# Operands of later head groups loaded in pieces, and the FFN's steps written out in one order

## The edit

A later group's queries and keys are loaded by four pieces (six transfers of 64 KB per block of queries or of keys, 48 in all) in place of 12 transfers of 256 KB. Group 1 is loaded right after the first turn's maxima in place of after the second's. Groups 2 and 3 are loaded piece by piece during the last turn of the group two before, each piece when the last `exp` matmul that reads those keys has run, in place of after that group's last product with V. QA is laid out by block, and the maxima of a turn go in two transfers in place of four, for which mparts is laid out by half. The string of the attention's steps stays as it is. The steps behind it are written anew: the FFN of all four blocks stands in the list now, the order of the tail's steps is another, the split of the weights for step 3 comes ahead of that of the down weights, and TensorE's wait for all readers of the scores' banks before the second block is gone.

```diff
     "eeeaeeexaeeeyeeeaeeeaeeeeeeaeeeneeeaoaaa")
 
-LAST_STEPS = (
-    "nwwuwwuqwuwduwdxwudywudoudqudxy")
-W_STEPS = [0, 1, 2, "down", 3, 4, 5, 6, 7]
+FFN_ROUND = "ududruudd" + "ud" * 4
+LAST_STEPS = "wwqnuwuwxuwyuwduwdouwduwdqdudx" + "udyudruudd" + "ud" * 4 + 2 * FFN_ROUND + "ddr"
+W_STEPS = [0, 1, 2, 3, "down", 4, 5, 6, 7]
 
...
     exps = [("exp",) + u + (h,) for u in UNIT_LIST for h in range(HG)]
     units, preps, splits = list(UNIT_LIST), list(range(PREP_ROUNDS)), list(W_STEPS)
-    ups, downs = list(range(IC)), list(range(IC))
+    ups, downs = ([(f, k) for f in range(BLOCKS) for k in range(IC)] for _ in range(2))
+    outs = list(range(BLOCKS))
     steps = []
...
             steps.append(("wsplit", splits.pop(0)))
         elif c == "u":
-            steps.append(("ug", ups.pop(0)))
+            steps.append(("ug",) + ups.pop(0))
         elif c == "d":
-            steps.append(("down", downs.pop(0)))
+            steps.append(("down",) + downs.pop(0))
+        elif c == "r":
+            steps.append(("out", outs.pop(0)))
     return steps
...
         pmax = sb("pmax", [P, 2, TPB, HG, NSLOT], f32)
         negmax = sb("negmax", [P, 2, TPB * HG], f32)
-        mparts = sb("mparts", [P, 2, HG, MROWS, TPB], f32r)
+        mparts = sb("mparts", [P, 2, 2, MROWS, PAIRS, TPB], f32r)
         mrows = sb("mrows", [MROWS * HG * TPB, 2, P], f32r)
         recip = sb("recip", [P, 2, TPB * HG], f32)
 
         a_ops = area(2 * 2 * PAIRS * SEQ * 4)
-        QA, _ = put("QA", [P, 2, PAIRS, SEQ], f32r, a_ops)
+        QA, _ = put("QA", [P, 2, BLOCKS, PAIRS, BW], f32r, a_ops)
         KA, _ = put("KA", [P, 2, PAIRS, SEQ], f32r, a_ops + 2 * PAIRS * SEQ * 4)
...
         v_proj, v_ready = sem("v_proj"), sem("v_ready")
         ops0_in = [sem(f"ops0_in{b}") for b in range(BLOCKS)]
-        ops_in, ones_ready, ones_in = sem("ops_in"), sem("ones_ready"), sem("ones_in")
+        ops_in = [sem(f"ops_in{b}") for b in range(BLOCKS)]
+        Q_PIECE = [[0], [1, 2], [], [3]]
+        PIECE = [16 * 2 * SLOTS * (1 + len(q)) for q in Q_PIECE]
+        ones_ready, ones_in = sem("ones_ready"), sem("ones_in")
         wa_hi = sem("wa_hi")
...
             sp.dma_start(wd_raw, W_down.rearrange("(c o) i -> o c i", o=P)).then_inc(wffn_in, 16)
 
-            def load_ops(g, toks, signal, slots=range(SLOTS)):
+            def load_q(g, b, signal, slots=range(SLOTS)):
 
                 for i in slots:
-                    for w, dst, part in ((0, QA, Q_SLOTS[i]), (1, KA, K_SLOTS[i])):
-                        src = scr[w, part, g * HG * DH:(g + 1) * HG * DH, toks]\
-                            .rearrange("(p m d) n -> m d p n", m=2, d=DH)
-                        for m in range(2):
-                            at = m * HALF + i * DH
-                            sp.dma_start(dst[at:at + DH, g % 2, :, toks].bitcast(f32), src[m]).then_inc(signal, 16)
+                    src = scr[0, Q_SLOTS[i], g * HG * DH:(g + 1) * HG * DH, b * BW:(b + 1) * BW]\
+                        .rearrange("(p m d) n -> m d p n", m=2, d=DH)
+                    for m in range(2):
+                        at = m * HALF + i * DH
+                        sp.dma_start(QA[at:at + DH, g % 2, b, :, :].bitcast(f32), src[m]).then_inc(signal, 16)
+
+            def load_k(g, b, signal, slots=range(SLOTS)):
+
+                toks = slice(b * BW, (b + 1) * BW)
+                for i in slots:
+                    src = scr[1, K_SLOTS[i], g * HG * DH:(g + 1) * HG * DH, toks]\
+                        .rearrange("(p m d) n -> m d p n", m=2, d=DH)
+                    for m in range(2):
+                        at = m * HALF + i * DH
+                        sp.dma_start(KA[at:at + DH, g % 2, :, toks].bitcast(f32), src[m]).then_inc(signal, 16)
 
...
                         if i < 4 * b + 4:
                             sp.wait_ge(scr_out[i], 16 * len(QK_ROUNDS[:4 * b + 4][i::PARTS]))
-                load_ops(0, slice(b * BW, (b + 1) * BW), ops0_in[b], slots)
+                load_q(0, b, ops0_in[b], slots)
+                load_k(0, b, ops0_in[b], slots)
+
+            def load_piece(g, b):
+
+                for c in Q_PIECE[b]:
+                    load_q(g, c, ops_in[b])
+                load_k(g, b, ops_in[b])
 
...
                     n = TURN_NO[g, b]
                     sp.wait_ge(mrows_ready, n + 1)
-                    for h in range(HG):
-                        at = h % 2 * HALF + ROWS
-                        dst = QA[at:at + MROWS, g % 2, h // 2, b * BW:(b + 1) * BW]\
-                            .rearrange("m (t q) -> m t q", t=TPB)
-                        sp.dma_start(dst.bitcast(f32), mrows[h * MROWS * TPB:(h + 1) * MROWS * TPB, n % 2, :]
-                                     .bitcast(f32)).then_inc(mrows_in[n % 2], 16)
-                    if (g, b) == (0, 1):
-                        load_ops(1, slice(0, SEQ), ops_in)
-                elif s[0] == "avout" and s[2] == BLOCKS - 1 and s[1] < GROUPS - 1:
-                    g = s[1]
-                    sp.wait_ge(av_done, (g + 1) * GROUP_UNITS)
+                    for m in range(2):
+                        at = m * HALF + ROWS
+                        dst = QA[at:at + MROWS, g % 2, b, :, :].rearrange("m p (t q) -> m (p t) q", t=TPB)
+                        half = slice(m * MROWS * PAIRS * TPB, (m + 1) * MROWS * PAIRS * TPB)
+                        sp.dma_start(dst.bitcast(f32), mrows[half, n % 2, :].bitcast(f32))\
+                          .then_inc(mrows_in[n % 2], 16)
+                    if n == 0:
+                        for k in range(BLOCKS):
+                            load_piece(1, k)
+                elif s[0] == "exp" and s[2] == BLOCKS - 1 and s[3] % TPB == TPB - 1 and s[4] == HG - 1:
+                    g, k = s[1], s[3] // TPB
                     if g + 2 < GROUPS:
-                        sp.wait_ge(ops_in, (g + 1) * (16 * 4 * SLOTS))
-                        load_ops(g + 2, slice(0, SEQ), ops_in)
-                    elif g == GROUPS - 2:
+                        sp.wait_ge(t_filled, T_NO[s] + 1)
+                        sp.wait_ge(ops_in[k], (g + 1) * PIECE[k])
+                        load_piece(g + 2, k)
+                    elif g == GROUPS - 2 and k == BLOCKS - 1:
+                        sp.wait_ge(t_filled, T_NO[s] + 1)
                         sp.dma_start(X1[:, :, :], x_t).then_inc(xre_in, 16)
...
                     pool.wait_ge(s_filled, S_NO[("rowmaxT",) + TURNS[n - 2]] + 1)
                 k = n % 2
-                part = [mparts[:, k, :, m, :] for m in range(MROWS)]
-                whole = negmax[:, k, :].rearrange("p (h t) -> p h t", h=HG)
+                part = [mparts[:, k, :, m, :, :] for m in range(MROWS)]
+                whole = negmax[:, k, :].rearrange("p (a m t) -> p m a t", m=2, t=TPB)
                 link(nc.gpsimd.tensor_copy(part[0], whole))
...
                 dve.wait_ge(s_filled, S_NO[s] + 1)
                 if n >= 2:
-                    dve.wait_ge(mrows_in[n % 2], n // 2 * (16 * HG))
+                    dve.wait_ge(mrows_in[n % 2], n // 2 * (16 * 2))
                 nc.vector.tensor_copy(mrows[:, n % 2, :],
...
                     weights_lo(s[1])
                 elif s[0] == "ug":
-                    ffn_chunk(0, s[1])
+                    ffn_chunk(*s[1:])
+                elif s[0] == "out":
+                    ffn_out(s[1])
                 elif s[0] == "rowmax":
...
                     if i == 0:
                         pe.wait_ge(swapped_in, 16 * 4)
-                elif k == 0 and (g, i) == (TURNS[g * BLOCKS][0], TURNS[g * BLOCKS][1] * TPB):
-                    pe.wait_ge(ops_in, g * (16 * 4 * SLOTS))
+                elif k == 0 and i % TPB == 0:
+                    for c in range(i // TPB + 1):
+                        pe.wait_ge(ops_in[c], g * PIECE[c])
                 bank = s_bank(s)
                 at = slice(m * HALF, m * HALF + ROWS)
                 for n, h in enumerate(heads):
                     last = nc.tensor.matmul(bank[:, n * width:(n + 1) * width],
-                                            QA[at, g % 2, h // 2, i * P:(i + 1) * P],
+                                            QA[at, g % 2, i // TPB, h // 2, i % TPB * P:(i % TPB + 1) * P],
                                             KA[at, g % 2, h // 2, k0:k0 + width],
...
                 if j + h == 0:
                     n = TURN_NO[g, b]
-                    pe.wait_ge(mrows_in[n % 2], (n // 2 + 1) * (16 * HG))
+                    pe.wait_ge(mrows_in[n % 2], (n // 2 + 1) * (16 * 2))
                 at = slice(h % 2 * HALF, h % 2 * HALF + ROWS + MROWS)
                 nc.tensor.matmul(psT[:, T_NO[s] % TRING, off:BW],
                                  KA[at, g % 2, h // 2, j * P:(j + 1) * P],
-                                 QA[at, g % 2, h // 2, b * BW + off:(b + 1) * BW],
+                                 QA[at, g % 2, b, h // 2, off:BW],
                                  start=True, stop=True).then_inc(t_filled, 1)
...
```

(42 more changed lines are left out.)

## The computation

```python
x = L0_attn_X                                    # (1, 2048, 256)
# attention sublayer, on _layernorm(x)
Xn = (X - mu) * rsqrt(var + 1e-5) * ln_g + ln_b
Q, K, V = (split_heads(Xn @ W + b) for each of q, k, v)      # 16 heads of 16
scores = einsum('bhqd,bhkd->bhqk', Q, K) / sqrt(16), causal
x = x + (softmax(scores) @ V, heads joined) @ Wo + bo
# FFN sublayer, on _layernorm(x)
h = fwht(x * SU_ug) / 64                         # Walsh-Hadamard transform
up   = h @ W_up.T   * (Wscale_ug[:1024] * 64)
gate = h @ W_gate.T * (Wscale_ug[1024:] * 64)
x = x + (fwht(silu(gate) * up * SU_dp) / 64) @ W_down.T * (Wscale_dp * 64)
```

## Where the time went without the edit

| | |
|---|---|
| Time, median of 3 | 673.75 us (673.45 to 674.13) |
| Profiled execution: own time, span | 669.84 us, 668.1 us |
| TensorE busy, whole span | 621.2 us (93%) |
| VectorE, ScalarE, GpSimd busy | 480.7, 399.2, 103.5 us |
| Mean granted clock of TensorE | 0.95 of full speed |
| Stretch 160 to 260 us: TensorE, VectorE, ScalarE busy | 93.90, 86.56, 73.66 us |
| Transfers QA and KA from the scratch, 256 KB each | 18 + 18, 12.7 and 16.3 us to landing |
| The same, 64 KB each (first group) | 24 + 24, 3.6 and 3.0 us to landing |
| SyncE: one issue of such a load | about 0.42 us, one each 0.46 us |
| SyncE: four issues of maxima for one turn | 2.58 us |
| SyncE: issues of maxima of the first two turns | from 69.88 us, the last of the second turn's until 92.98 us |
| VectorE writes the first turn's mrows at | 63.5 us |
| TensorE transposes the second turn's maxima at | 89.8 us |
| TensorE's first `exp` matmul of the second turn | 95.23 us |
| SyncE: loads of group 2 issued, then four of maxima | 202.6 to 208.0 us, then from 210.99 us |
| SyncE: loads of group 3 issued, then four of maxima | 305.0 to 312.1 us, then from 312.84 us |
| Transfers while group 2's loads run (212 to 228 us) | 115 to 127 GB/s at a DMA share of about 1.0 |

### Its profile

How to read it: one execution, slowest core, us unless ns; L and a number is a source line. 1 busy time by engine, 2 the same in 40 slices (tenths; PEclk the granted TensorE clock), 3 DMA queues, 4 the chain that set the end, 5 groups by cost and what they waited for, 6 DMA issues and landing times.

```text
span 668.1 us, 11148 instructions
## 1 busy us (share of the span) xinstructions
PE 621.2 (93%) x4253; PEld 373.7 (56%) x4257; DVE 480.7 (72%) x900; ACT 399.2 (60%) x817; POOL 103.5 (15%) x155
## 2 busy tenths in 40 slices
PE   1999699999999699999799999999998897999997
PEld 1887244446445244445344445454547786888886
DVE  5878499899999679999779999885225663434333
ACT  3553366476878467878577788887775432332331
POOL 4204251501011101012101011031241000000000
PEclk9999699699999879999979899999989897999999
DMA  6988139100008700007700004000000000000000
GB/s 205 317 281 252 37 56 125 13 1 3 2 2 106 85 1 2 2 2 96 96 1 2 1 1 144 2 2 1 2 1 0 1 1 0 32 1 32 0 32 32
DMA packets 19661, 33.02 MB, mean 49 GB/s; under 512 B 2276, under 2 KB 12552, under 8 KB 18440
## 3 DMA queue, kind: packets, MB, share of 16 engines
q1 hardware_dynamic: 19608, 32.30, 22.0%
HBM read 21.32 MB, written 10.49 MB: 48 GB/s over the span
## 4 chain that ended last, share of the span: by engine, by line
PE 74%; DVE 11%; DMA 7%; SPq 3%; ACT 3%; issue 2%; DVEq 0%; POOL 0%; ACTq 0%
PE psA L1118 17%; PE psT L1102 15%; PE psT L984 13%; PE psS L1079 9%; DVE pmax L807 7%; PE psS L984 6%; DMA QA<-mrows 6%; PE psA L1153 3%; PE psS L1153 3%; PE psS L1087 2%; SPq L411 1%; PE psS L1127 1%; PE psT L1033 1%; PE psS L1183 1%; ACT PR L697 1%
## 5 line engine op out<-in xcount | busy, mean ns | idle before, releaser
L807 DVE TENSOR_REDUCE pmax<-psS 128x1 f32<-128x512 f32 (+3 forms) x576 | 338.9, 654 | 44.2 <-PE psS L1087 28.9
L697 ACT ACTIVATE PR<-psT 128x512 f32<-128x512 f32 (+3 forms) x640 | 294.3, 543 | 96.2 <-PE psT L1102 93.4
L1102 PE MATMUL psT<-QA,KA 50*128 50x512 f32 (+3 forms) x640 | 207.3, 441 | 16.9 <-DMA QA<-mrows 15.5
L1079 PE MATMUL psS<-KA,QA 48*128 48x512 f32 (+3 forms) x640 | 188.2, 421 | 0.4 <-DVE V L795 0.2
L1102 PEld LDWEIGHTS psT<-QA,KA 50*128 50x128 f32 x640 | 102.3, 193 | 112.6 <-ACT PR L697 86.7
L1118 PE MATMUL psA<-PR,VG 128*32 128x512 f32 (+3 forms) x1280 | 152.7, 557 | 0.0
L1079 PEld LDWEIGHTS psS<-KA,QA 48*128 48x128 f32 x640 | 96.9, 193 | 57.1 <-DVE pmax L807 42.8
L576 POOL TENSOR_SCALAR_AFFINE_SELECT PR<-PR 128x512 f32<-128x512 f32 x64 | 40.5, 635 | 144.6 <-ACT PR L697 144.3
L666 ACT ACTIVATE sg<-psT,cols 128x512 f32<-128x512 f32 x32 | 22.0, 689 | 67.3 <-PE psT L984 39.1
L1118 PEld LDWEIGHTS psA<-PR,VG 128*32 128x32 f32 x1280 | 26.8, 110 | 43.5 <-issue 33.3
L984 PE MATMUL psT<-X2h,UGh 128*128 128x512 f32 x96 | 39.5, 411 | 5.8 <-DVE UGl L902 4.4
(11 more groups left out here) (147 smaller groups left out, 767.9 us busy)
## 6 DMA issues: line engine op xcount, KB each, us to landing
scr<-parts SPq DMA_DIRECT2D x16, 512.0 KB, 4.3
QA<-scr SPq DMA_DIRECT2D x18, 256.0 KB, 12.7
KA<-scr SPq DMA_DIRECT2D x18, 256.0 KB, 16.3
xin<-L_attn_X SPq DMA_DIRECT2D x4, 512.0 KB, 6.2
X<-L_attn_X SPq DMA_DIRECT2D x1, 2048.0 KB, 8.5
out<-yst SPq DMA_DIRECT2D x4, 512.0 KB, 3.7
QA<-scr SPq DMA_DIRECT2D x24, 64.0 KB, 3.6
KA<-scr SPq DMA_DIRECT2D x24, 64.0 KB, 3.0
```

Of the source, the lines that this page charges most:

```text
L697: nc.scalar.activation(PR[:, u % PRING, h, off:BW], psT[:, n % TRING, off:BW], ACT.Exp, scale=float(DH) ** -0.5).then_inc(t_read, 1)
L807: nc.vector.tensor_reduce(pmax[:, TURN_NO[g, i // TPB] % 2, i % TPB, heads[0]:heads[-1] + 1:2, slot], psS[:, S_BANK[S_NO[s]], 0:len(heads) ...
L1079: last = nc.tensor.matmul(bank[:, n * width:(n + 1) * width], QA[at, g % 2, h // 2, i * P:(i + 1) * P], KA[at, g % 2, h // 2, k0:k0 + widt ...
L1102: nc.tensor.matmul(psT[:, T_NO[s] % TRING, off:BW], KA[at, g % 2, h // 2, j * P:(j + 1) * P], QA[at, g % 2, h // 2, b * BW + off:(b + 1) * ...
```

## A guess before measuring

TensorE was taken to set the attention's pace (93.9 us busy of 100), VectorE close behind (86.6 us). 673.75 - 10.3 (waits) - 5 (half clock) - 5 (tail) + 3 (group 1's loads) = 656.5 us, range 649 to 665 us.

## Measured

The kernel now needs 3.3% less time.

The changed kernel takes 650.78 us (median of 4 executions, 649.53 to 654.44) against 673.76 us before: a ratio of 0.9668 with a 95% interval of 0.9625 to 0.9710, 23.0 us less by the medians. The profiled executions lie closer together, 669.84 and 651.92 us, with spans of 668.1 and 650.2 us: 17.9 us.

The account below looks back on a forecast made before the run.

Parts of the forecast that it names:

- The waits themselves: TensorE's two waits for row maxima after later groups' operand loads, near 211 and 313 us: both go, 10.3 us gained.
- The half clock behind them: After those two waits TensorE is fully busy at half clock some 6 us twice, costing about 2.5 us each: 5 us gained.
- The tail: TensorE's tail waits for split weights, the last block's normalised tile and its split: reordering gains 5 of 8.8 us.
- Group 1's loads at the start: 48 loads after the first maxima keep SyncE until about 93 us, making the second turn's maxima late: 3 us net cost.
- some half clock: Slower clock after the second turn's maxima land 1 to 4 us late; no separate size, within the 3 us net cost.
- The rival: At the start and group ends, 2 KB pieces back up before the maxima, waits return: about 680 us; chance of slower 0.03.

## Looking back

### Why the prediction was right, and which terms were off

The forecast was 656.5 us with 649 to 665 us as the range; measured were 650.78 us. The direction and the main mechanism were right. Of the four terms, the two for the waits and for the clock behind them were too small (10.3 and 5 us forecast, 11.3 and 8.5 measured), the gain in the tail was too large (5 against 1.7), and the cost of group 1's early loads was too small in the profiled execution (3 against 6.6). The errors have both signs: the forecast gain of 17.3 us lies next to the 17.9 us between the profiled executions partly by luck.

**The main cause.** Before the change SyncE issued the large operand loads of a later head group ahead of a turn's row maxima, and TensorE could use these small transfers only 18 us after the last of them was issued, while it stood idle for 5.9 and 4.4 us. Moving just the old 256 KB loads behind those maxima, with no pieces and the old tail, gave 652.08 us against 673.09 (ratio 0.9694), and the two pairs of turns that held the waits took 47.16 and 45.54 us, where the changed kernel took 47.09 and 45.52 and the kernel before 58.29 and 54.09. Leaving the pieces in but issuing them at the old place gave 670.16 us, with waits of 4.0 and 4.1 us. So the place in SyncE's order is the cause of nearly all the gain (21.0 of 23.0 us by the medians); cutting the loads into pieces is not. The pieces are one way to get the early place, since each can start when its part of the operand tile is free.

The Trainium skill, "DMA: Bandwidth & Descriptors", section on queues, rings and completion order, says that each DMA engine takes descriptors in the order of its ring. By that, a small transfer behind a large load has to wait for it; the trace agrees, with maxima issued from 210.99 to 213.57 us behind the loads and used by TensorE at 231.51 us.

What the waits and the clock cost can be read where TensorE takes up the maxima, at the first `exp` matmul of turns (1, 2) and (2, 2). In the kernel before:

```profile
231.51 0.81 PE L1102 MATMUL psT<-QA,KA 50*128 50x512 f32 x2 [5.87 <-DMA QA<-mrows]
...
333.09 0.76 PE L1102 MATMUL psT<-QA,KA 50*128 50x512 f32 x1 [4.44 <-DMA QA<-mrows]
```

In the changed kernel:

```profile
230.76 0.39 PE L1118 MATMUL psT<-QA,KA 50*128 50x512 f32 x1
...
322.52 0.49 PE L1118 MATMUL psT<-QA,KA 50*128 50x512 f32 x1
```

A turn is one head group and one block of queries; its end is read here off the start of ScalarE's copy of the attention result. The last column is the kernel before with its waits filled by matmuls on constants; the maxima came up to 1.1 us later in that execution.

| us | before | after | waits filled |
|---|---|---|---|
| end of turn (1, 0) to first `exp` of (1, 2) | 20.2 | 13.9 | 20.4 |
| from there to the end of (1, 2) | 38.1 | 33.2 | 33.3 |
| end of turn (2, 0) to first `exp` of (2, 2) | 18.6 | 13.7 | 19.7 |
| from there to the end of (2, 2) | 35.4 | 31.8 | 31.8 |

**The waits themselves: 10.3 us forecast, 11.3 us measured.** The forecast took the idle time named in the profile, 5.9 and 4.4 us. The two matmuls start 6.3 and 4.9 us later than in the changed kernel, 1.0 us more together. Behind them nothing else is lost at full clock: with constants multiplied through both waits, the rest of the two turns took as long as in the changed kernel, though ScalarE and VectorE had stood still as well.

**The half clock behind them: 5 us forecast, 8.5 us measured.** From the first `exp` matmul to the end of its turn the kernel before took 4.9 and 3.6 us longer than the changed one, and with TensorE kept busy through the waits, so that the granted clock stayed at 1.00, this was gone. The step that failed is the reading of the stretch at half clock, which I took to be 6 us long, at 2.5 us each time; behind the first wait the rows are at 0.50, 0.50 and 0.66 from 232 to 244 us, behind the second at 0.50 and 0.54 from 334 to 342. The Trainium skill, "TensorE: Matmul & The Clock Gate", section on HAM oscillation, describes a kernel whose clock swings because it waits for transfers between its matmuls. The trace agrees, with the clock at 0.50 from 232 us on, after a stretch in which TensorE was busy 0.49 us of 4.

Busy time by stretch in the kernel before, behind the first wait (length, PE, PEld, DVE, ACT, POOL, PEclk, DMA share, GB/s):

```profile
236.00:240.00 4.00, 4.00 (x17) 1.71 (x17) 2.60 (x5) 1.94 (x5) 0.00 (x0) 0.50 0.00 0
240.00:244.00 4.00, 4.00 (x22) 1.90 (x22) 2.57 (x5) 2.38 (x5) 0.00 (x0) 0.66 0.00 0
244.00:248.00 4.00, 4.00 (x35) 1.51 (x32) 3.82 (x7) 3.19 (x7) 0.00 (x0) 1.00 0.01 4
```

A busy TensorE here is not a fast one: of matmuls of mixed shapes it ran 17 in the 4 us at 0.50 and 35 in the 4 us at 1.00.

**The tail: 5 us forecast, 1.7 us measured, none of it seen to come from the new order.** With the tail's old letters in the changed kernel, the stretch from the next-to-last turn to the end took 169.69 us against 169.67; the kernel before took 171.40. Even these 1.7 us are no more than the scatter: two other profiled runs with the new tail took 169.1 and 171.1 us. The step that failed was to count waits that a reorder takes away and none that it makes. The new order saved 1.8 us of the wait for the last block's normalised tile, and paid for it at the weight splits. TensorE's waits for these rose from 4.4 to 6.8 us, of which 5.4 us come at steps 4 to 6, whose splits stand two to four entries ahead of their matmuls in the new list and seven to ten in the old; 1.6 us for the down weights joined them. All named waits of TensorE in the tail sum to 9.8 us before and 9.9 after. The 1.4 us for the last block's split are gone in both kernels with the FFN written out in the list, so the letters did not take them away.

**Group 1's loads at the start: 3 us against the change forecast, 6.6 us measured in the profiled execution.** The wait of 2.5 us before the second turn's maxima lies within the 1 to 4 us of the forecast, and the pieces did hold SyncE until 93.3 us. But the second turn took 27.69 us in place of 21.12, 4 us more than the wait, since the clock was at 0.51 from 100 to 110 us where it had been 1.00. The size that failed is thus this "some half clock". With these loads put behind the second turn's maxima, the second turn took 21.13 us again. The cost is not there in each execution: in one with the early loads, whose first turn ended some 4 us later, the second turn took 21.12 us with no wait. By the medians the kernel with late loads (649.32 us) is not told from the changed one. That the first turn ends 1.8 us earlier in the changed kernel lies within the scatter of 5 us between profiled executions of its code; what can be read is that two transfers of maxima were issued in 1.4 us where four took 2.6.

**The rival.** Its condition was that pieces with rows of 2 KB load no faster than the 121 GB/s of the large loads and back up in front of the maxima, for a time of about 680 us. Group 1's pieces loaded at 135 GB/s from 72 to 93 us, with the transfer engines half busy (a share of 0.50). The limit was SyncE's issues, about 0.45 us each, and not the transfers. At the start these issues did make the maxima late, by the 2.5 us above; at the ends of the groups no wait for maxima was left.

**What the trace does not cover.** The profiled executions differ by 17.9 us: -11.2 and -8.6 us in the two pairs of turns, -1.5 in turn (2, 3), +5.5 in the first three turns, -0.4 and -1.7 at the end. The medians differ by 23.0 us. The profiled execution of the kernel before took 669.84 us; thirteen later ones ran from 669.17 to 678.73 us, with mean granted clocks from 0.953 down to 0.933. One place for such a spread is seen: in the run with filled waits, the third turn, which lies ahead of them, took 51.77 us against 45.49, in the same code, with the clock at 0.65 and 0.66 from 130 to 150 us against 1.00. Whether this makes up the other 5 us was not measured.

### What to carry to other kernels

In a queue that one engine issues in program order, ask of each large load which small transfer stands next behind it and how soon it is wanted. Putting the load behind that transfer costs one moved line and may give all that finer pieces give. Price a wait of TensorE by the time to the next turn's end, not by its idle time alone: here 10.3 us of idle time were worth 19.8 us, 8.5 of them by the clock. Take the profile of one execution for what it is: a stretch of half clock can be there in one and not in the next. When weight splits and transposes are reordered around waits, count the waits that the new order makes.

### What was not expected of the hardware

The small pieces used the transfer engines less for the same bytes. Transfers from 170 to 245 us in the kernel before (queue: packets, MB, share of 16 engines; the landing in us at the end of the load's line):

```profile
q1 hardware_dynamic: 656, 3.18, 34.9%
...
QA<-scr SPq DMA_DIRECT2D x6, 256.0 KB, 13.4
KA<-scr SPq DMA_DIRECT2D x6, 256.0 KB, 16.9
```

and in the changed kernel:

```profile
q1 hardware_dynamic: 2412, 3.20, 15.7%
...
QA<-scr SPq DMA_DIRECT2D x24, 64.0 KB, 2.4
KA<-scr SPq DMA_DIRECT2D x24, 64.0 KB, 2.4
```

That is 34.9% against 15.7% for 3.2 MB, with runs of 8 KB in the first and of 2 KB in the second. The Trainium skill, "DMA: Bandwidth & Descriptors", section on bandwidth, advises the other way, to gather transfers into 1 MiB or more; its figures are for loads to 128 partitions issued from GpSimd, and these go to 16 from SyncE. The kernel took about as long with either size (652.08 us with the large loads moved, 650.78 with the pieces). No run here tells why the same bytes took less of the engines' time.

The clock also fell with TensorE busy all the time. In the profiled execution of the kernel before it was 0.72 in this stretch, with no idle time in the rows before it:

```profile
372.00:378.00 6.00, 6.00 (x47) 2.82 (x44) 5.95 (x11) 5.37 (x11) 0.00 (x0) 1.00 0.00 0
378.00:384.00 6.00, 6.00 (x33) 2.26 (x33) 4.48 (x8) 3.71 (x8) 0.40 (x1) 0.72 0.01 3
```

The changed kernel had 1.00 throughout that turn and took 1.5 us less for it. This is no gain of the change: the old code with its waits filled took 37.3 us for the turn, as the changed kernel did, and so did the changed kernel with its pieces issued at the old place, where both waits were back. Why the clock fell in this one execution was not found.
